# Routed rows kept as fp16 halves and loaded by a transposing DMA instead of TensorE transposes

### What does this kernel compute?

```python
xn = layernorm(x)
shared_out = (silu(xn @ w1) * (xn @ w2)) @ w3          # hidden size 1024
scores = sigmoid(xn @ router_w)                        # (4096, 16)
_, top_idx = top_k(scores + expert_bias, 2)
# each expert e, hidden size 256, weighted by its gate where it was chosen:
routed += ((silu(xf @ rw1[e]) * (xf @ rw2[e])) @ rw3[e]) * gate[e][:, None]
return x + attention(xn) + shared_out + routed
```

### What does the change do?

The kept rows become two fp16 halves per row: GpSimd copies the high half and subtracts for the low half. The DRAM table has 512 fp16 values per slot instead of 256 fp32, the same bytes. Each pair is loaded by `dma_start_transpose` (256 rows of 512 fp16 values, landing as 4 blocks of 128 partitions x 256 slots), and the gate and up product reads that tile as its stationary operand. The TensorE transpose of the rows, ScalarE's high copy and VectorE's low subtraction of them go. The load of pair r now waits until the gate and up product of pair r-2 is done, and the store that follows it in SyncE's order is that of pair r-3 (`LAG`), before r-5.

```diff
-        xs_dram = nc.dram_tensor("rows_by_slot", (NT * P, D), F32, kind="Internal").ap()
+        xs_dram = nc.dram_tensor("rows_by_slot", (NT * P, 2 * D), F16, kind="Internal").ap()
...
-        xs = [wcut(2 * D).rearrange("p (t d) -> p t d", t=2) for _ in range(2)]
-        r_x = [[wcut(D, F16) for _ in range(2)] for _ in range(2)]
+        r_xT = [wcut(2 * D, F16).rearrange("p (x k s) -> p x k s", x=2, k=KD) for _ in range(XB)]
...
             def load_rows(r, par):
-                sp.dma_start(xs[par], xs_pairs[r] if isinstance(r, int) else
-                             xs_pairs[bass.ds(r, 1)].rearrange("a p t d -> p (a t) d")).then_inc(s[f"xs_in{par}"], 16)
+                rows = xs_pairs[r] if isinstance(r, int) else xs_pairs[bass.ds(r, 1)].rearrange("a s d -> (a s) d")
+                sp.dma_start_transpose(r_xT[par].rearrange("p x k s -> p (x k) s"), rows).then_inc(s[f"xs_in{par}"], 16)
...
-            LAG = 5
+            LAG = 3
             def routed(r, par):
-                sp.wait_ge(s["rx_full"], r - 1)
+                sp.wait_ge(s["ab_full"], 2 * r - 2)
                 load_rows(r, par)
                 store_rows(r - LAG, 1 - par)
...
-                nc.gpsimd.tensor_copy(dst, xnr[par]).then_inc(s["xn_kept"], 1)
+                nc.gpsimd.tensor_copy(hi, xnr[par]).then_inc(s["xn_high"], 1)
+                pool.wait_ge(s["xn_high"], n + 1)
+                nc.gpsimd.tensor_tensor(lo, xnr[par], hi, ALU.subtract).then_inc(s["xn_kept"], 1)
...
             def routed(r, par):
-                x_high(r + 1, 1 - par)
                 gated(r, par)
...
             def routed(r, par):
-                x_low(r + 1, 1 - par)
                 gated(r, par)
...
             def gate_up(r, par, free=True, experts=None):
                 experts = experts or experts_of(r)
-                pe.wait_ge(s["rx_low"], r + 1)
+                pe.wait_ge(s[f"xs_in{par}"], (r + (-par)) * 8 + 16)
...
-                            i = mm(ps[:, j, :], r_x[x][par][:, at_:at_ + P], weights_at(e, w * EXPERT + k * 2 * RH, 2 * RH),
+                            i = mm(ps[:, j, :], r_xT[par][:, x, k, j * P:(j + 1) * P], weights_at(e, w * EXPERT + k * 2 * RH, 2 * RH),
...
             def routed(r, par, free=True):
                 up_experts = experts_of(r)
-                x_transposed(r + 1, 1 - par)
                 gate_up(r, par, experts=up_experts)
```

More of the change, by code:

```diff
@@ L37 @@
 B_FIRST = 6
+XB = 2
 EPS = 1e-5
@@ L129, in moe_layer @@
         x_rows = a["L0_attn_hidden_states"].rearrange("b (t p) d -> b p t d", p=P)
-        xs_pairs = xs_dram.rearrange("(r t p) d -> r p t d", p=P, t=2)
+        xs_pairs = xs_dram.rearrange("(r s) d -> r s d", s=2 * P)
         ys_pairs = ys_dram.rearrange("(r t p) d -> r p t d", p=P, t=2)
@@ L191, in moe_layer @@
         assert at[0] <= (NE + 1) * EXPERT - NTOK * D, at[0]
-        xn = arena[:, (NE + 1) * EXPERT - NTOK * D:].rearrange("p (t d) -> p t d", t=NTOK)
+        xn = arena[:, (NE + 1) * EXPERT - NTOK * D:].bitcast(F16).rearrange("p (t x d) -> p t x d", t=NTOK, x=2)
         group_of = {e: ((e + 2) * EXPERT - ((NE + 1) * EXPERT - NTOK * D) - 1) // D // (NTOK // GROUPS) for e in range(E_EARLY, NE)}
@@ L202, in moe_layer @@
         w12_raw = work[:, 2080:2080 + 2 * KD * SH].rearrange("p (i k h) -> p i k h", i=2, k=KD)
-        w3_raw = xn[:, NTOK - SC:, :]
+        w3_raw = arena[:, (NE + 1) * EXPERT - SC * D:].rearrange("p (c d) -> p c d", c=SC)
         wat = [0]
@@ L215, in moe_layer @@
         assert wat[0] <= 2080 + 2 * KD * SH
-        xs = [wcut(2 * D).rearrange("p (t d) -> p t d", t=2) for _ in range(2)]
         assert wat[0] <= 2080 + 2 * KD * SH, wat[0]
-        wat[0] = 0
-        r_x = [[wcut(D, F16) for _ in range(2)] for _ in range(2)]
+        r_xT = [wcut(2 * D, F16).rearrange("p (x k s) -> p x k s", x=2, k=KD) for _ in range(XB)]
+        assert wat[0] <= 2080 + 2 * KD * SH, wat[0]
+        wat[0] = 4 * D
         r_silu = [wcut(RH) for _ in range(2)]
@@ L274, in moe_layer @@
             "bias_psum bias_ready pads_ready "
-            "x_in0 x_in1 ln_stats ln_mv ln_var ln_rstd ln_shift xn_made xn_kept xb_made xT_high "
+            "x_in0 x_in1 ln_stats ln_mv ln_var ln_rstd ln_shift xn_made xn_high xn_kept xb_made xT_high "
             "unit_full act_empty dve_empty s_full s_max s_taken s_exp s_summed soft_sum vector_step routed_each p_ready "
@@ L280, in moe_layer @@
             "raw_in_early a_full silu_done h_done hh_high hh_low y_full y_in0 y_in1 y_done y2_stored0 y2_stored1 "
-            "xs_in0 xs_in1 rx_full rx_high rx_low ab_full r_silu_done r_h_done rh_full rh_high rh_low "
+            "xs_in0 xs_in1 ab_full r_silu_done r_h_done rh_full rh_high rh_low "
             "ry_full ry_done ys_stored0 ys_stored1 "
@@ L313, in _ @@
             sp.dma_start(xs_dram.rearrange("(p a) d -> p a d", p=P),
-                         zero[:, :].unsqueeze(1).to_broadcast([P, NT, D])).then_inc(s["xs_zeroed"], 16)
+                         zero[:, :].bitcast(F16).unsqueeze(1).to_broadcast([P, NT, 2 * D])).then_inc(s["xs_zeroed"], 16)
             def attention(n, par, load=True):
@@ L385, in _ @@
             load_rows(1, 1)
[L386 to L390, removed]
-            LAG = 5
+            shared(3, B_FIRST)
+            LAG = 3
             def routed(r, par):
-                sp.wait_ge(s["rx_full"], r - 1)
+                sp.wait_ge(s["ab_full"], 2 * r - 2)
                 load_rows(r, par)
                 store_rows(r - LAG, 1 - par)
-            for r in range(3, LAG + 1):
-                sp.wait_ge(s["rx_full"], r - 1)
+            for r in range(2, LAG + 1):
+                sp.wait_ge(s["ab_full"], 2 * r - 2)
                 load_rows(r, r % 2)
@@ L439, in keep_rows @@
                 pool.wait_ge(s["xn_made"], n + 1)
-                dst = xn[:, n * TB:(n + 1) * TB, :] if isinstance(n, int) else xn[:, bass.ds(n * TB, TB), :]
-                nc.gpsimd.tensor_copy(dst, xnr[par]).then_inc(s["xn_kept"], 1)
+                hi, lo = (xn[:, n * TB:(n + 1) * TB, x, :] if isinstance(n, int) else xn[:, bass.ds(n * TB, TB), x, :] for x in range(2))
+                nc.gpsimd.tensor_copy(hi, xnr[par]).then_inc(s["xn_high"], 1)
+                pool.wait_ge(s["xn_high"], n + 1)
+                nc.gpsimd.tensor_tensor(lo, xnr[par], hi, ALU.subtract).then_inc(s["xn_kept"], 1)
             def normalise(n, par):
@@ L501, in _ @@
                     pool.indirect_dma_start(out=xs_dram, out_offset=bass.IndirectOffsetOnAxis(ap=slots[:, k, t:t + 1], axis=0),
-                                            in_=xn[:, t, :], in_offset=None).then_inc(scattered[t // (NTOK // GROUPS)], 16)
+                                            in_=xn[:, t, :, :].rearrange("p x d -> p (x d)"), in_offset=None).then_inc(scattered[t // (NTOK // GROUPS)], 16)
             pool.wait_ge(s["routed_max"], 1)
@@ L642, in _ @@
                                   scale=scl[:, 10:11]).then_inc(s["routed_high"], 1)
-            def x_high(r, par):
-                act.wait_ge(s["rx_full"], r + 1)
-                ev.activation(r_x[0][par], ps[:, 2 + par, :], ACT.Identity).then_inc(s["rx_high"], 1)
             def gated(r, par):
@@ L665, in _ @@
             act.wait_ge(s["hh_low"], B_FIRST * SC)
-            x_high(0, 0)
             for r in range(4):
-                x_high(r + 1, (r + 1) % 2)
                 gated(r, r % 2)
@@ L1102, in _ @@
             w3_low(NE - 1)
-            def x_low(r, par):
-                dve.wait_ge(s["rx_high"], r + 1)
-                v.tensor_tensor(r_x[1][par], ps[:, 2 + par, :], r_x[0][par], ALU.subtract).then_inc(s["rx_low"], 1)
             def gated(r, par):
@@ L1117, in h_low @@
                 v.tensor_tensor(r_hh[1][par], ps[:, 4 + par, :], r_hh[0][par], ALU.subtract).then_inc(s["rh_low"], 1)
-            x_low(0, 0)
             shared_out(B_FIRST - 1, 1)
-            x_low(1, 1)
             gated(0, 0)
             def routed(r, par):
-                x_low(r + 1, 1 - par)
                 gated(r, par)
@@ L1421, in _ @@
             batch(B_FIRST - 2, 0)
[L1424 to L1432, removed]
             def experts_of(r):
@@ L1451, in gate_up @@
                         for k in range(KD):
-                            at_ = (2 * j + k) * P
-                            i = mm(ps[:, j, :], r_x[x][par][:, at_:at_ + P], weights_at(e, w * EXPERT + k * 2 * RH, 2 * RH),
+                            i = mm(ps[:, j, :], r_xT[par][:, x, k, j * P:(j + 1) * P], weights_at(e, w * EXPERT + k * 2 * RH, 2 * RH),
                                    start=(n == 0 and k == 0), stop=(n == 2 and k == KD - 1))
@@ L1483, in _ @@
                 down(b, 1, c)
+            down(b, 1, SC - 1)
             pe.wait_ge(s["h_done"], B_FIRST * SC + 2)
-            x_transposed(0, 0, free=False)
-            down(b, 1, SC - 1)
-            x_transposed(1, 1, free=False)
             pe.wait_ge(s["routed_low"], 2 * NE + 2)
@@ L1490, in _ @@
             for r in range(4):
```

(2 more changed lines are left out.)

### Where does the old version spend its time?

The page is one execution under the profiler, slowest core; times in us unless marked ns, Lnnn a source line. Parts: engine busy times, 40 slices in busy tenths (PEclk is TensorE's granted clock), DMA queues, the critical chain, the costliest instruction groups (busy, mean ns, idle before and its releaser), DMA issues.

```text
span 801.0 us, 15781 instructions
## 1 busy us (share of the span) xinstructions
PE 657.0 (82%) x5756; PEld 431.5 (54%) x5757; DVE 533.9 (67%) x989; ACT 300.3 (37%) x503; POOL 201.9 (25%) x175
## 2 busy tenths in 40 slices
PE   0674849769769778899996999899999999998870
PEld 0444546556556554565553555566666666654430
DVE  4788678788788748866885888744545444435664
ACT  1231233313213232333331667555555555532220
POOL 1231222132132010177770000000000000057774
PEclk9987879898898899999998999999999999999996
DMA  8880101011010016358455100233333333246474
GB/s 283 279 274 1 53 2 54 3 52 54 0 52 27 2 53 208 124 178 276 169 172 164 54 27 1 79 106 105 114 111 116 105 105 113 74 146 204 148 248 119
DMA packets 78205, 89.17 MB, mean 111 GB/s; under 512 B 5576, under 2 KB 73552, under 8 KB 78160
## 3 DMA queue, kind: packets, MB, share of 16 engines
q1 hardware_dynamic: 71264, 71.33, 27.6%
q0 software_dynamic: 6176, 16.79, 6.3%
q10 hardware_dynamic: 720, 0.41, 0.2%
HBM read 47.61 MB, written 40.90 MB: 110 GB/s over the span
## 4 chain that ended last, share of the span: by engine, by line
PE 36%; DVE 27%; POOL 18%; issue 11%; ACT 3%; DMA 2%; ACTq 0%; SPq 0%; DVEq 0%; POOLq 0%
PE ps L1453 13%; POOL arena L512 8%; POOL rows_by_slot L501 8%; PE ps L1475 7%; DVE global_q L764 3%; DVE arena L1083 3%; PE ps L1228 2%; DVE softmax_max L811 2%; PE ps L1255 2%; DVE softmax_sum L845 2%; PE ps L1462 2%; PE ps L1431 2%; DVE work L919 2%; ACT arena L637 2%; PE ps L1290 2%
## 5 line engine op out<-in xcount | busy, mean ns | idle before, releaser
L512 POOL DMA_INDIRECT arena<-routed_by_slot,slots x64 | 65.4, 1021 | 287.4 <-DMA routed_by_slot<-work 268.2
L1453 PE MATMUL ps<-arena,work 128*128 x480 | 110.1, 379 | 0.8 <-DVE work L1107 0.8
L1372 PE MATMUL ps<-shared_w_high,work 128*128 128x256 f16 x512 | 79.8, 280 | 27.8 <-ACT work L618 13.9
L618 ACT ACTIVATE work<-work 128x512 f16<-128x512 f32 x64 | 40.3, 630 | 124.8 <-DVE work L919 124.8
L1358 PE MATMUL ps<-xn_T_high,shared_w_high 128*128 128x512 f16 x256 | 78.7, 390 | 3.5 <-DVE slots L992 2.7
L1358 PE MATMUL ps<-xn_T_high,shared_w_low 128*128 128x512 f16 x256 | 78.7, 390 | 0.0
L1372 PEld LDWEIGHTS ps<-shared_w_high,work 128*128 128x128 f16 x512 | 48.5, 100 | 55.0 <-ACT work L618 19.2
L1358 PE MATMUL ps<-xn_T_low,shared_w_high 128*128 128x512 f16 x256 | 77.6, 385 | 0.0
L501 POOL DMA_INDIRECT rows_by_slot<-arena,slots x64 | 63.9, 999 | 51.9 <-DVE slots L992 32.7
L1453 PEld LDWEIGHTS ps<-arena,work 128*128 128x128 f16 x480 | 47.0, 98 | 48.8 <-issue 1.2
L1112 DVE SCALAR_TENSOR_TENSOR work<-ps,w_derived,work 128x256 f32<-128x256 f32 x80 | 38.7, 484 | 46.3 <-ACT work L652 46.3
(11 more groups left out here) (199 smaller groups left out, 1237.8 us busy)
## 6 DMA issues: line engine op xcount, KB each, us to landing
arena<-in_L_ffn_routed_w_dram SPq DMA_DIRECT2D x48, 256.0 KB, 4.8
rows_by_slot<-zeros SPq DMA_DIRECT2D x1, 10240.0 KB, 34.7
work<-rows_by_slot SPq DMA_DIRECT2D x40, 256.0 KB, 2.7
routed_by_slot<-work SPq DMA_DIRECT2D x40, 256.0 KB, 2.2
arena<-_attn_hidden_states_dram SPq DMA_DIRECT2D x8, 512.0 KB, 4.4
x_plus_attention<-arena SPq DMA_DIRECT2D x8, 512.0 KB, 3.2
work<-x_plus_attention SPq DMA_DIRECT2D x8, 512.0 KB, 6.5
plus_shared<-work SPq DMA_DIRECT2D x6, 512.0 KB, 3.2
```

The costliest lines, as they stand in the source:

```text
L512: pool.indirect_dma_start(out=picked[:, k, t, :], out_offset=None, in_=ys_dram, in_offset=bass.IndirectOffsetOnAxis(ap=slots[:, k, t:t + 1 ...
L618: ev.activation(s_hh[0][q], s_h[q], ACT.Identity).then_inc(s["hh_high"], 1)
L1372: i = mm(ps[:, 4 + 2 * par + t // 2, (t % 2) * D:(t % 2 + 1) * D], s_hh[x][q][:, t * P:(t + 1) * P], w3[w][:, c, :], start=(c == 0 and j = ...
L1453: i = mm(ps[:, j, :], r_x[x][par][:, at_:at_ + P], weights_at(e, w * EXPERT + k * 2 * RH, 2 * RH), start=(n == 0 and k == 0), stop=(n == 2 ...
```

### What were the times without the change?

| | |
|---|---|
| median of 3 runs | 799.69 us (799.32 to 802.3) |
| profiled execution, span | 801.0 us |
| TensorE (PE) busy | 657.0 us, 82% |
| VectorE busy | 533.9 us, 67% |
| ScalarE busy | 300.3 us, 37% |
| GpSimd busy | 201.9 us, 25% |
| DMA moved | 89.17 MB, mean 111 GB/s |

### What happened to the run time?

The kernel needs nearly the same time, 0.46% more.

The changed kernel takes 804.39 us in the median of 4 runs (804.27 to 805.21), the kernel before 799.73 us (799.32 to 802.3): a ratio of 1.0046 with a 95% interval of 1.0028 to 1.0064 (the two medians alone give 1.0058), slower by a little.

What follows compares the result with a forecast made beforehand. It took TensorE to bound the routed stage before (4.77 us an iteration) and a loop through SyncE's store and load after: 1.9 + 4.0 = 5.9 us, 40 x (5.9 - 4.77) = 45 us slower, near 845 us, range 785 to 920 us.

Steps and rivals of the forecast that it cites:

- the rule for the period: Routed stage: an iteration lasts about 1.9 us, until the load leaves, plus the load's landing time; 5.9 us forecast.
- the landing time put into it: Routed stage: the transposing load lands in about one and a half times the plain load's 2.7 us, 4.0 us.
- What the change frees: Routed stage: removing the row transposes could give back 0.44 us of TensorE time in each of 40 iterations, 17.6 us.
- The full sum: Routed stage: 40 x 0.44 = 17.6 us given back, for 782 us if TensorE stays the bound.
- That the load would hang on a store: SyncE's queue: the load of pair r+1 stands behind the store of pair r-3, leaving about 1.9 us into iteration r.
- 4.6 us for a plain load: Routed stage: the period if the transposing load is as quick as the plain one, 2.7 us; almost nothing gained.
- GpSimd's extra subtraction: Attention stage: GpSimd's added subtraction should fit into its idle time; no cost was counted.

### Why was the prediction wrong?

The forecast was 845 us with a range of 785 to 920 us, and clearly slower; measured were 804.39 us against 799.73 us. The time lies in the range, which spans 135 us, and the side is right, but the size is a tenth of what was forecast (4.7 us against 45 us). Two steps failed, the rule for the period and the landing time put into it, and putting either one right, alone, takes about 31 us off the forecast.

**What the change frees: right.** The forecast read 0.44 us of TensorE time for the row transposes out of an iteration of 4.77 us, because the next group of matmuls starts 0.44 us after them although each set lasts 0.60 us. With the store behind each load made two pairs older, the iteration took 4.33 us, and the kernel 786.86 us, 14.1 us less than the kernel before timed beside it (800.98 us). The full sum was 17.6 us. The routed stage, from the first to the last gate and up matmul, shortened from 185.1 to 170.5 us, 14.6 us. From the third pair on it gained 15.7 us (176.17 to 160.47 us), the full 0.44 us in each of the 36 iterations that had held a transpose. Its start lost 1.1 us: from the first to the third gate and up product it took 7.60 us instead of 6.50 us. There the first two products took 6.67 us where one takes 2.6 us in the steady stage. The granted clock was 0.50 of full speed (1.2 GHz) between 505 and 510 us and 0.85 between 510 and 515 us (0.66 and 1.00 before), behind an idle gap of TensorE of 2.58 us at 501.7 to 504.3 us (1.92 us before), and 0.33 us of waiting for the third pair's load followed. The other four transposes of the 40 lay in and ahead of this start. How much each of these costs was not isolated.

**That the load would hang on a store: right, and the main cause of the measured outcome.** In the changed kernel SyncE issues the load of pair r+1 behind the store of pair r-3, whose result is evicted (copied out of PSUM by ScalarE) only as iteration r begins. The chain is gate and up product, down product, eviction, store, load, landing, and the gate and up product two iterations after the first, and it takes 9.68 us where TensorE needs 8.66 us for two iterations. That leaves 17.5 us of idle time ahead of the gate and up products, 15.7 us of it until rows had landed, nearly as much as the 17.6 us that the removed transposes could free. Only the number that says which store stands behind the load was changed, from the one three pairs back to the one five pairs back, and the time fell from 804.4 to 786.9 us, those 17.5 us to 2.3 us and the 15.7 us to 0.3 us. With a plain load in place of the transposing one, which leaves out the transposition so that the products take untransposed rows, and the store three pairs back the kernel still took 799.7 us, and with both changes 785.2 us.

**The step that failed: "The period becomes about 1.9 us plus the landing time".** This lets the delay repeat in every iteration, as if the store were always measured from the late start of the iteration. It is not. The store waits for the down product of the iteration before, and when the gate and up product then waits for its rows, that down product is already over. In the trace the store left at 592.82 us, before the delayed iteration began at 592.88 us, and the next load, at 593.44 us, was in time. So the loop of dependences spans two iterations: TensorE's 4.34 us (592.88 to 597.22), 1.15 us to the store (597.22 to 598.37), 0.88 us to the load and 3.31 us to the start that it releases, 9.68 us together and 4.84 us an iteration. A wait of about 1 us then shows up in every second iteration. What the load's path takes beyond TensorE's own iteration therefore counts half: even with the landing time that I assumed, 4.0 us, this loop gives (4.33 + 1.9 + 4.0) / 2 = 5.1 us an iteration and 40 x 0.35 = 14 us more, about 814 us, instead of 845 us. With the plain load in place of the transposing one the same loop closes: 4.34 + 1.15 + 0.93 + 3.02 = 9.44 us, or 4.72 us an iteration. That the forecast's rule, with 4.6 us for a plain load, came near this is luck: with the links of that trace it would give 1.15 + 0.93 + 3.02 = 5.10 us.

**The second step that failed, "about one and a half times that, 4.0 us": the price of the transposing load was too high, and this weighs as much as the wrong loop.** It landed in 3.2 us in the median, where the plain load of the same 256 KB took 2.7 us. With 3.2 us the forecast's own rule gives 1.9 + 3.2 = 5.1 us an iteration, 13 us more and about 813 us, still nearly three times the measured change. With both put right, (4.33 + 1.9 + 3.2) / 2 = 4.72 us an iteration; the 4.84 us of the trace has in addition, over two iterations, 0.22 us between landing and first matmul and 0.13 us more on the way to the load, less 0.11 us by which this load was quicker than the median. What transposing adds shows in the issue, 1.23 to 1.29 us in the queue of SyncE in the steady stage instead of 0.38 us, and in the packets, of which 47,177 are under 512 bytes instead of 5,576. The Trainium skill says in "Advanced Engine Details and Errata", section X-Bar Transpose (TRN2), that "TRN2 transpose DMAs are as fast as regular DMAs". This case's trace does not agree for a single load of 256 KB, with 3.2 against 2.7 us; and where nothing waited for it, 786.9 us with it and 785.2 us without, the difference is within the spread of the runs.

**GpSimd's extra subtraction: right to leave it out.** It takes 17.0 us in 8 pieces of 2.1 us in the attention stage, and the scatter of the rows, which comes after that stage, began at 335.4 us against 337.5 us in the kernel before. So it delayed nothing that these traces show.

### What carries over to other kernels?

When an issuing queue takes its work in order, list for each load what stands ahead of it and what that waits for: a load behind a store inherits the store's wait, and whether it leaves one iteration or two ahead of its use decided here whether the saving arrived. To price such a loop, follow it until it closes, add up its links and divide by the number of iterations it spans. Check that the starting point of each link is really moved by the delay before you let the delay repeat. After taking work off the bounding engine, look at the idle time ahead of its first consumer of loaded data; if it is about as large as the work removed (here 15.7 us until the rows had landed, and 17.6 us), look for a larger distance in the pipeline.

### What did the hardware show unexpectedly?

A transposing load of 256 KB cost only 0.3 us (3.09 against 2.79 us in the chain) to 0.5 us more than a plain one from issue to landing, though its issue held SyncE's queue for 1.23 us instead of 0.38 us: at least a part of the 0.85 us by which the issue is longer overlaps with the transfer. With the store behind each load made two pairs older, a stretch with TensorE at work all the time (560 to 600 us) had a mean busy share of the DMA engines of 0.49 with the transposing load and 0.37 with the plain one, at 125 and 118 GB/s. The transposing load thus occupies them longer for the same bytes. Whether that costs time in a kernel that is bound by its transfers was not tested.
